# Three runs of dummy matrix products in the TensorE program of a four-layer graph kernel

## What was changed

A new stage `awake` issues n plain products of 128x128 by 128x512 on the adjacency tile BTH. They write the bank that the stream's next chunk will write, after that bank's last reader, and nothing reads what they write, as the next chunk starts its sum afresh. It stands in three places of TensorE's list: 20 products between `0.spread` and `0.wout` (on stream 1's bank for `1.t2`), 10 between `2.qv` and `2.score`, and 16 between `3.score` and `3.spread`. `begin` only gets its bank wait from a shared helper; other engines' lists are the same.

```diff
-                0.spread 0.wout 1.t2 0.scatter 1.l2.0 1.l2.1 1.l2.2 1.l2.3 2.neigh1 2.conv1 2.pair2
...
+                0.spread 1.awake.20 0.wout 1.t2 0.scatter 1.l2.0 1.l2.1 1.l2.2 1.l2.3 2.neigh1
...
-                2.gather 3.t2 3.l2.0 3.l2.1 3.l2.2 3.l2.3 2.qv 2.score 2.spread 2.wout 3.gather 3.qv
-                2.scatter 3.score 3.spread 3.wout 3.scatter""",
+                3.giant1 3.giant2 2.gather 3.t2 3.l2.0 3.l2.1 3.l2.2 3.l2.3 2.qv 2.awake.10 2.score
+                2.spread 2.wout 3.gather 3.qv 2.scatter 3.score 3.awake.16 3.spread 3.wout 3.scatter""",
...
+            chunks = list(pe_steps)
+            begun = [0] * STREAMS
+
+            def reader(stage, i):
+
+                old, j = bank_user[stage, i]
+                return last_reader[old] + (2 if old == "score" else j,)
+
+            def awake(turn, s, n):
+
+                stage, i = chunks[begun[s] % len(chunks)]
+                done, steps, what, j = reader(stage, i)
+                pt.wait_ge(done[s], after(steps, turn, what, j))
+                for _ in range(n):
+                    T.matmul(bank[s][bank_of(stage, i)][:, :], BTH[:, 0, 0:P], BTH[:, 0, :], start=True, stop=True)
+
             def begin(turn, s, stage, i, *needs):
 
-
+                assert chunks[begun[s] % len(chunks)] == (stage, i)
+                begun[s] += 1
...
-                    old, j = bank_user[stage, i]
-                    done, steps, what = last_reader[old]
-                    needs += ((done, steps, what, 2 if old == "score" else j),)
+                    needs += (reader(stage, i),)
```

More of the change, by code:

```diff
@@ L370, in build_program @@
                 0.l2.3 1.lot.1 1.tz.3 1.lot.2 1.lot.3 1.giant1 0.gather 0.qv 0.score 1.giant2
-                0.spread 0.wout 1.t2 0.scatter 1.l2.0 1.l2.1 1.l2.2 1.l2.3 2.neigh1 2.conv1 2.pair2
[L372 to L375, removed]
-                2.gather 3.t2 3.l2.0 3.l2.1 3.l2.2 3.l2.3 2.qv 2.score 2.spread 2.wout 3.gather 3.qv
-                2.scatter 3.score 3.spread 3.wout 3.scatter""",
+                0.spread 1.awake.20 0.wout 1.t2 0.scatter 1.l2.0 1.l2.1 1.l2.2 1.l2.3 2.neigh1
+                2.conv1 2.pair2 2.neigh2 1.gather 1.qv 1.score 2.step1 1.spread 1.wout 2.t1
+                1.scatter 2.step2 2.tz.0 2.tz.1 2.lot.0 2.tz.2 3.neigh1 3.conv1 2.lot.1 3.pair2
+                2.tz.3 2.lot.2 3.neigh2 2.lot.3 2.giant1 3.step1 3.t1 2.giant2 3.step2 3.tz.0 3.tz.1
+                3.lot.0 3.tz.2 2.t2 3.lot.1 2.l2.0 2.l2.1 3.tz.3 3.lot.2 3.lot.3 2.l2.2 2.l2.3
+                3.giant1 3.giant2 2.gather 3.t2 3.l2.0 3.l2.1 3.l2.2 3.l2.3 2.qv 2.awake.10 2.score
+                2.spread 2.wout 3.gather 3.qv 2.scatter 3.score 3.awake.16 3.spread 3.wout 3.scatter""",
             "scalar": """w.adj w.low w.lowt w.v 0.x0 w.rowsum w.lmat 0.t0 w.pw0 0.neigh1 w.r2 0.conv1 0.triple 0.pair2 w.pw1
@@ L1741, in _ @@
                       "pw2": w_pw2, "r2": w_r2, "r3": w_r3, "rt": w_rt, "weights": w_weights, "picked": w_picked,
-                      "soft": w_soft, "end": w_q,
+                      "soft": w_soft, "end": w_q, "awake": awake,
                       "neigh1": neigh1, "conv1": conv1, "pair2": pair2, "neigh2": neigh2, "t1": t1,
```

## What the kernel has to compute

```python
x = _layernorm(x + _L0_gnn_ref(x, adj, ...))   # two graph convolutions with relu
x = _layernorm(x + _L1_gnn_ref(x, adj, ...))   # 8 Euler steps of a graph ODE
x = _layernorm(x + _L2_gnn_ref(x, adj, adj, ...))  # scaled copies of x, concatenated, @ W + b
x = _layernorm(x + _L3_gnn_ref(x, ...))        # attention over 256 edges, 4 heads
...
# _L3_gnn_ref
Xq = (H @ W_lin.T).reshape(bt, n, h, dh)
Xv = (H @ W_val.T).reshape(bt, n, h, dh)
e = jnp.einsum('behd,hd->beh', jax.nn.leaky_relu(Xq[:, src] + Xq[:, dst], LRELU_SLOPE), a)
e = e + jnp.log(A0[src, dst] + EPS)[None, :, None]
attn = ...                                     # softmax of e over the edges with one src
Y = jax.ops.segment_sum(attn[..., None] * Xv[:, dst], src, num_segments=n)
return Y @ W_out.T
```

## Where the time went without the edit

| | before |
|---|---|
| median of three runs | 699.86 us |
| the profiled execution's own time | 695.69 us |
| its span | 693.9 us |
| mean granted TensorE clock, share of full | 0.923 |
| PE busy | 578.9 us (83%) |
| DVE (VectorE) busy | 470.1 us (68%) |
| ACT (ScalarE) busy | 340.2 us (49%) |
| POOL (GpSimd) busy | 230.7 us (33%) |
| chain that ended last, by engine | PE 63%, DVE 22%, ACT 7% |

### Profiler output for the unedited kernel

The page is one execution under the profiler, slowest core; times in us unless marked ns, Lnnn a source line. Parts: engine busy times, 40 slices in busy tenths (PEclk is TensorE's granted clock), DMA queues, the critical chain, the costliest instruction groups (busy, mean ns, idle before and its releaser), DMA issues.

```text
span 693.9 us, 9197 instructions
## 1 busy us (share of the span) xinstructions
PE 578.9 (83%) x2942; PEld 489.3 (71%) x2942; DVE 470.1 (68%) x1256; ACT 340.2 (49%) x805; POOL 230.7 (33%) x223
## 2 busy tenths in 40 slices
PE   4789679999889999969785698999999998585842
PEld 3678467959668899758764577898879996482731
DVE  6957892638575694578999697357465293796676
ACT  4785446553340774415862745744416652581303
POOL 3652545112374022131574524603540025213022
PEclk9999889979999999988999899999999999895667
DMA  8200000100010003100213204000000003003004
GB/s 240 95 0 2 0 0 1 42 4 9 0 32 1 0 1 122 61 0 13 59 51 121 63 0 122 2 1 1 1 0 1 1 9 114 0 1 121 1 0 121
DMA packets 28549, 24.60 MB, mean 35 GB/s; under 512 B 3786, under 2 KB 22730, under 8 KB 28500
## 3 DMA queue, kind: packets, MB, share of 16 engines
q1 hardware_dynamic: 27060, 19.25, 9.1%
q0 software_dynamic: 1440, 4.72, 2.3%
HBM read 15.58 MB, written 8.39 MB: 35 GB/s over the span
## 4 chain that ended last, share of the span: by engine, by line
PE 63%; DVE 22%; ACT 7%; POOL 3%; issue 3%; DMA 2%; SPq 0%; ACTq 0%; DVEq 0%; POOLq 0%
PE bank L1380 34%; PE bank L1672 12%; DVE stats L1191 5%; PE bank L1589 5%; PE bank L1588 3%; PE bank L1565 2%; ACT XF L919 2%; ACT ZH L687 2%; POOL ZL L613 2%; PE bank L1702 2%; PE bank L1575 2%; DVE XF L1284 1%; PE bank L1645 1%; PE bank L1445 1%; DVE XF L1360 1%
## 5 line engine op out<-in xcount | busy, mean ns | idle before, releaser
L636 POOL TENSOR_TENSOR small<-small,minus_half 128x8 f32<-128x8 f32 x32 | 54.8, 1714 | 245.3 <-DVE small L1184 245.3
L613 POOL TENSOR_TENSOR ZL<-XF,ZH 128x512 fp32r<-128x512 f32 x64 | 84.9, 1359 | 103.2 <-ACT ZH L687 103.2
L687 ACT ACTIVATE ZH<-bank 128x128 fp32r<-128x128 f32 (+1 forms) x112 | 35.6, 324 | 100.8 <-PE bank L1380 100.4
L1163 DVE TENSOR_TENSOR ZL<-bank,ZH 128x128 fp32r<-128x128 f32 (+1 forms) x112 | 37.9, 345 | 64.9 <-ACT XF L687 52.8
L919 ACT ACTIVATE XF<-XF,small 128x128 f32<-128x128 f32 x128 | 51.9, 487 | 60.3 <-POOL small L638 49.2
L1380 PE MATMUL bank<-QH,YR 128*128 128x384 f32 x256 | 75.9, 337 | 0.0
L1589 PE MATMUL bank<-ZL,BTH 128*128 128x512 f32 x192 | 72.5, 408 | 0.0
L1588 PE MATMUL bank<-ZH,BTH 128*128 128x512 f32 x144 | 59.4, 412 | 2.0 <-POOL ZL L613 2.0
L1191 DVE BATCH_NORM_STATS2 stats<-XF 128x6 f32<-128x128 f32 x256 | 55.8, 281 | 2.2
L1672 PE MATMUL bank<-ZH,RH 128*128 128x512 f32 x128 | 51.7, 404 | 2.6 <-POOL ZL L613 2.2
L1672 PE MATMUL bank<-ZL,RH 128*128 128x512 f32 x128 | 51.3, 401 | 0.0
(11 more groups left out here) (278 smaller groups left out, 1524.5 us busy)
## 6 DMA issues: line engine op xcount, KB each, us to landing
XF<-in_x SPq DMA_DIRECT2D x16, 256.0 KB, 4.1
XT<-in_xT SPq DMA_DIRECT2D x16, 256.0 KB, 3.3
x_rows<-XF SPq DMA_DIRECT2D x16, 256.0 KB, 2.6
out_x<-XF SPq DMA_DIRECT2D x16, 256.0 KB, 2.8
XF<-in_adj SPq DMA_DIRECT2D x4, 256.0 KB, 3.4
late<-in_L_gnn_W SPq DMA_DIRECT2D x1, 448.0 KB, 3.9
Z<-x_rows,ends_at POOLq DMA_INDIRECT x16, 3.6
Q<-in_L_gnn_w_neigh SPq DMA_DIRECT2D x2, 64.0 KB, 4.4
```

What stands on the lines that cost most here:

```text
L613: g.tensor_tensor(lo, whole, raw(hi), ALU.subtract).then_inc(pool_done[s], 1)
L636: g.tensor_tensor(sm[:, 6, :], sm[:, 5, :], minus_half[:, :], ALU.pow).then_inc(pool_done[s], 1)
L687: return A.activation(out_, in_, ACT.Copy, **more)
L1163: ins = (v.tensor_tensor(lo, part, raw(hi), ALU.subtract) if shift is None else v.scalar_tensor_tensor(lo, part, shift, raw(hi), ALU.add, ...
```

## A guess before measuring

The prediction put TensorE on the chain only after long idle stretches that VectorE ends, with products then at half speed. Terms: 1.5 + 2.1 + 1.7 = 5.3 us, so 699.9 - 5.3 = 694.6 us, range 691.5 to 699.0.

## Timing with the edit

The kernel now needs 0.87% less time.

The median fell from 699.84 us (694.63 to 702.08, 17 runs) to 692.59 us (689.96 to 697.37, 17 runs). The ratio is 0.9913 with a 95% interval of 0.9891 to 0.9935, so between 4.5 and 7.6 us of 699.84. That is faster, and inside the forecast range of 691.5 to 699.0 us.

What follows compares the result with a forecast made beforehand.

Steps and rivals of the forecast that it cites:

- first term: First group's output products: clock stays up over 2.5 us idleness after 20 dummies, 3.78 to about 1.9 us; 1.5 us gained.
- second term: Third group's scores: after 10 dummies, 2.3 us idle, 3.57 falls to about 1.8 us, next two products halve; 2.1 us gained.
- third term: Fourth group's tail: 16 dummies delay spread 1.8 us, spread and output products take 3.8 instead of 7.35 us; 1.7 us net.
- some 4 us: Third place, 16 dummies starting cold: if clock rises after some 4 us, nine products cost 4.3 us and seven 1.7.

## Review

### Why the prediction was right

**The cause.** The kernel became faster because TensorE ran at its full clock where it stood alone on the chain: at the third group's scores (3.57 us for eight products at a granted clock of 0.50 before, 1.89 us at 1.00 after) and at the fourth group's spread and output products (3.78 and 3.64 us before, 1.99 and 2.05 after). With the same dummy instructions in the same places but 8 columns wide, those products took 3.57 and 3.78 us again and the kernel 697.10 us against 697.34 before, a ratio of 0.9997 (0.9970 to 1.0024). The whole change gave 0.9913 (0.9891 to 0.9935), and 0.9923 on another chip.

**The forecast sum** was 5.3 us, to 694.6 us. Measured were 692.59 and 692.95 us; the two intervals span 3.7 to 7.6 us of gain. That the sum of the terms came out close is in part luck: read from the trace of the change, the three stretches became 0.5, 3.3 and 1.8 us shorter, 5.5 us together, so 1.0 us too much in the first term was made up by 1.2 us too little in the second. The medians fell by 7.25 and 6.83 us; where the rest comes from was not settled (below).

**The first term, 1.5 us at the first group's output products, was the step that failed.** It assumed that the clock stays up over 2.5 us of idleness behind the 20 dummies. In all three executions traced with 20 dummies of 512 columns it did not: after 2.55 to 2.57 us the clock fell in the middle of the products, which took 2.9 to 3.1 us instead of the forecast 1.9, and the stretch became 0.5 us shorter. With 30 dummies, which worked for 7.10 us instead of 4.87, only 0.32 us stayed idle, the clock held at 1.00, and products and transposes together took 3.55 us instead of 5.21. So VectorE was not the limit there. With the 20 dummies at this place alone the kernel took 697.49 us against 697.34 before, a ratio of 0.9995 (0.9970 to 1.0019).

**The second term, 2.1 us at the scores, held.** It assumed that the 2.3 us of idleness behind the 10 dummies would not cost the clock. In the change 2.0 us were left and the clock stayed at 1.00; scores and the two products behind them took 2.4 us instead of 4.5. What the sum had not seen is that the clock rose earlier in the transposes and gathered products that start 18 us later, too: the stretch that holds both was 3.0 to 3.35 us shorter in all four executions traced with these dummies. In the kernel with only the last run of dummies it was 2.0 us shorter with none in it; with only the first run, and with dummies of 8 columns, it was 0.2 us longer; so the extra 1 us can fall to a kernel without working dummies there as well. With this place alone the kernel took 695.11 us against 697.34, a ratio of 0.9971 (0.9940 to 1.0002).

**The third term, 1.7 us at the tail, held in size, with a spread that was not foreseen.** The forecast let the 16 dummies ahead of the fourth group's spread products end after 6.0 us (nine at half clock, at an estimated 0.48 us each); in the three executions traced with 46 or 56 working dummies they took 5.76 to 5.89 us and the stretch became 1.65 to 1.78 us shorter. With this place alone they took 6.68 us and 0.84 us were left: with 0.43 us for a dummy at half clock (seven in 3.00 us) and 0.24 at full (30 in 7.10 us), that is an estimate of 10 slow dummies, 4.3 us of work, before the clock rose in the one case and 15, or about 6.4 us, in the other. The "some 4 us" of the forecast was met only in the first. The time of that kernel, 697.84 us against 697.34 before, a ratio of 0.9998 (0.9964 to 1.0031), does not resolve the gain.

**What the single executions hide.** The clock that is granted differs between executions of one program: on one chip the kernel before took 694.35 us at a mean granted clock of 0.924 in one execution and 701.59 us at 0.909 in another. The Trainium skill, "TensorE: Matmul & The Clock Gate", Part 1 (The HAM clock gate), says that the activity monitor runs freely, not in step with the kernel, so that the number of slow products varies from run to run. The spread of the mean clock in one program, 0.909 to 0.924, agrees with it. The dummies' 5.76 and 6.68 us fit it as well, but come from two kernels. The two traces alone gave 3.2 us because the profiled execution of before was a short one and the one after was 1.3 us later before any dummy had run and lost 1.5 us at an untouched place.

**What stays open.** Some 80 us behind the first place, from 393 to 402 us, the granted clock was 1.00 in all four executions with 20 or 30 working dummies there and 0.62 in the three of changed kernels without them, and the stretch around it differed by 1.2 to 1.4 us (0.6 with 30 dummies); but the profiled execution before held the clock there without dummies. Whether the first place brings this about was not settled, nor whether the three places give more together (0.77 to 0.87%) than one by one (0.36%, with an uncertainty of about 0.5%). The kernel before had a median of 697.34 us on the chip of the single places and of 699.84 and 699.78 us on the two chips of the whole change, so part of that gap can lie in what they were compared with; this was not tested.

### What to carry to other kernels

Look for products on the chain that run at half clock behind idle time, and price them by the same products elsewhere at full clock; dummies pay only where they fit into idle time. In this kernel dummies of 512 columns raised or held the clock at two of the three places and dummies of 8 columns at none. Let them reach close to the products: at the first place 2.55 to 2.57 us of remaining idleness lost the clock in three executions of three and 0.32 us kept it in one, and at the scores 2.00 to 2.05 us kept it in four of four. Where the dummies themselves start at half clock, they must end near the moment at which the next operand is ready, since their overrun (here about 1.6 us: in the change the spread began 10.40 us after the last product ahead of the dummies had ended, and 8.79 us after it before) comes off the gain. Judge a change of this size by many runs and by stretches between equal events, as one pair of executions can be off by more than the gain.

### What the runs showed of the hardware beyond expectation

- TensorE can be busy for 7.4 us without the clock rising. In the kernel with only the first dummies, spread and output products of the third group fill 7.39 of 7.40 us, at a granted clock of 0.50 throughout:

```profile
638.70:646.10 7.40, 7.39 (x24) 5.97 (x24) 2.78 (x7) 1.15 (x3) 0.28 (x1) 0.50 0.21 63
```

- The same short idle stretch ended either way. Ahead of the fourth group's second pass of products with RH and RL, about 580 us into the execution and with no dummies near, TensorE sits idle for 2.15 to 2.16 us in every kernel. In four of the eight executions traced (two of the change, one with 30 dummies and one with 8 columns) the clock fell in or behind that idle time and the stretch was 1.5 us longer than in the other four. What decides it was not found. The four that lost the clock are the four with dummies at all three places, so a cost of the change is not excluded; but the kernel with the first place alone has the same TensorE list up to there and kept the clock. The first products behind the idle time, in the kernel before and in the change, and the window of the change that holds both:

```profile
578.35 0.47 PE L1672 MATMUL bank<-ZH,RH 128*128 128x512 f32 x1 [2.16 <-POOL ZL L613]
...
578.92 0.77 PE L1687 MATMUL bank<-ZH,RH 128*128 128x512 f32 x1 [2.15 <-POOL ZL L613]
```

```profile
576.00:582.00 6.00, 3.85 (x11) 2.78 (x10) 1.55 (x3) 2.19 (x4) 4.48 (x4) 0.74 0.09 34
```

- The two levels alone appear in steady stretches (0.50 and 1.00). The Trainium skill, "TensorE: Matmul & The Clock Gate", Part 1, says that the clock gate takes only two settings, half rate and full rate; the steady stretches agree. The 0.69 over the first group's output products is the mean of a window in which the clock goes from the full level to half.
